# A graph layer's two-pass sort on one core: ranks per lane over units of four chunks, and lane masks made by ScalarE in PSUM

## The chip, the cores and the metric

The kernel runs on one core of a Trainium2 chip. The metric is the device time of one execution in microseconds, lower is better. Engines are named as in the profile: PE (matrix products; PEld is its weight load), DVE (vector), ACT (scalar activation), POOL (general purpose, which also issues the indirect DMAs), SP (DMA queue).

## What is computed

A graph neural network layer over N = 6250 nodes and E = 206250 edges, then a residual and a layer norm. Cut to what matters:

```python
xj = node_features[col]                      # gather per edge
m0 = ...xj, dist, r_vec, weights...          # message, 64 scalars
m1 = ...                                     # message, 32 vectors
agg = segment_sum(concat(m0, m1), row, n)    # sum over the edges of a row
u0, u1 = ...node_features, agg, weights...
x = layernorm(x + node_features + concat(u0, u1))
```

The sum over edges is done by one-hot products, block of 128 rows by block of 128 rows. For that the edges are first sorted by block of their row. This sort is what the change touches.

## The kernel before

The edges lie as 128 partitions by 1616 columns. Four columns are a chunk (404 chunks), and NB = 49 is the number of blocks of 128 nodes. The program has five stages, each engine with an instruction stream of its own, held together by semaphores alone; the order of work on each engine is the order in which its stream is written.

1. **Count.** DVE compares 16 columns at a time with the 49 block numbers (`mark_counted`, L954, 101 times), PE counts them by products with a column of ones (`count`, L1378). Beside it ACT and POOL split the edge attributes into three bf16 parts: ACT copies the attributes to bf16 (L640), POOL subtracts the copy from the attributes (L585), three copies and two subtractions over all 1616 x 4 values, each waiting for the one before.
2. **Tables.** After the counting DVE makes the low seven bits of the rows and the first part of the records (L966 to L970), splits the columns (L973, L975), and then a chain of small instructions on DVE and PE makes prefix sums and tables of where each chunk's edges of each block go.
3. **Rank pass.** For each unit of two chunks (202 units): DVE `mark` (L1052, one-hot of 8 columns over 49 blocks), PE `rank` (five products, the three in L1427 for the columns of a lane that come ahead, into one bank), DVE `pick` (L1060, the rank times the one-hot) and `place_` (L1066, the sum over the blocks). POOL spreads the offsets that the last product adds (`spread_offsets`, L593, for two units at once), ACT compares run numbers for each chunk (`compare_runs`, L658) and PE multiplies these by run steps (L1436, L1438). Between these, once per four units, a block of 128 nodes is turned by PE (`turn_nodes`, L1449), copied by ACT (`copy_nodes`, L665), multiplied by the weights (`multiply_nodes`, L1459 to L1463) and copied out by ACT (`copy_rows`, L673).
4. **Sort pass.** For each chunk: DVE makes one-hots of the run (`sort_operands`, L1118, L1120) and spreads the records under a lane mask (`spread_records`, L1123); ACT makes the other two one-hots (`take_off` L702, `compare_last` L710); PE multiplies (`sort`, L1495) and adds what the chunk before left (L1498); ACT copies the chunk's run index (L717) and the sorted records (L718, `copy_sorted`); POOL writes the records with an indirect DMA (L609). Once per four chunks DVE compares lanes (`compare_lanes`, L1107) and turns the result into the integer mask (`mask_lanes`, L1111).
5. **Edges.** Gather, products and layer norm (L622 on). The change doesn't touch it.

## Time and profile before

| | |
|---|---|
| three runs | 3548.85, 3549.37 (median), 3554.71 us |
| the profiled execution | 3534.0 us, span 3532.2 us |
| busy share PE, DVE, ACT, POOL | 86%, 89%, 82%, 66% |
| mean granted TensorE clock | 0.933 |

The span runs from the first to the last instruction of that execution; 1.8 us lie around it. Shares are of the whole span and hide that the stages have different limits; the stages are read one by one below. A row of the timeline gives start and length in us, engine, line, operation, tiles, and in brackets the idle time of the engine ahead of it with what ended it. A granted clock of 1.0 is the higher of TensorE's two levels (2.4 GHz), 0.5 the lower (1.2 GHz); a mean lies between.

### The profile page before, as it was taken

To read this page: it belongs to the slowest core of one execution; us is meant where nothing else is said; L and a number is where in the kernel's file an instruction comes from. 1 tells how busy PE (TensorE), PEld (TensorE's weight loads), DVE (VectorE), ACT (ScalarE), POOL (GpSimd) and SP (SyncE) were. 2 spreads that over 40 slices of the span, in tenths; PEclk is the share of its full clock that TensorE was granted. 3 is DMA by queue.
4 is the path that set the end of the run, shared out by engine and by line. 5 is a ranking of instruction groups with operands and counts; after the bars stand their busy time and mean duration, and the time that the engine had idled before them with its cause. 6 is when DMAs were issued, how large, how long until landed. Compare 5 with 4: busy or idle time off the path is not lost.

```text
span 3532.2 us, 86877 instructions
## 1 busy us (share of the span) xinstructions
PE 3032.1 (86%) x18620; PEld 2370.3 (67%) x18620; DVE 3133.7 (89%) x6632; ACT 2889.1 (82%) x10552; POOL 2343.4 (66%) x2242
## 2 busy tenths in 40 slices
PE   4699976777774778999999999999999999999977
PEld 4477743333334767888777877777787787778764
DVE  7699999999983446999999999999999999999978
ACT  5255569999994667999999999999999999999975
POOL 4011137777775777777777777777777777777760
PEclk9988977777777999999999999999999999999998
DMA  3011111111116666666666666666666666666671
GB/s 146 1 49 49 49 39 47 46 47 46 47 48 188 180 180 177 173 177 173 173 170 172 173 173 173 173 173 173 168 172 169 174 171 168 173 172 170 172 134 21
DMA packets 272736, 466.26 MB, mean 132 GB/s; under 512 B 156777, under 2 KB 181821, under 8 KB 272317
## 3 DMA queue, kind: packets, MB, share of 16 engines
q0 software_dynamic: 122496, 419.30, 43.7%
q1 hardware_dynamic: 149949, 44.44, 5.4%
q14 instruction: 275, 2.25, 0.2%
q8 instruction: 16, 0.26, 0.0%
HBM read 414.61 MB, written 48.97 MB: 131 GB/s over the span
## 4 chain that ended last, share of the span: by engine, by line
PE 29%; DVE 25%; issue 24%; DVEq 9%; POOL 8%; DMA 4%; SPq 1%; POOLq 1%; ACT 0%; ACTq 0%
PE psum L1518 6%; DVEq L1172 6%; POOL space L622 5%; DVE space L1237 5%; PE psum L1519 4%; PE psum L1521 3%; DMA space<-node_table,space 3%; PE psum L1555 3%; DVE space L1250 2%; DVE space L1176 2%; POOL edge_table L609 2%; PE psum L1427 2%; DVE space L954 2%; DVE space L1182 2%; DVE space L1222 1%
## 5 line engine op out<-in xcount | busy, mean ns | idle before, releaser
L622 POOL DMA_INDIRECT space<-node_table,space x1712 | 1810.3, 1057 | 575.1 <-issue 470.4
L1518 PE MATMUL psum<-space 128*128 128x192 f32 x3424 | 915.2, 350 | 203.8 <-DVE space L1193 203.4
L855 ACT ACTIVATE space<-psum,space 128x64 f32<-128x64 f32 x3136 | 708.6, 402 | 160.8 <-PE psum L1555 123.2
L1519 PE MATMUL psum<-space 128*128 128x160 f32 x3424 | 756.6, 303 | 0.0
L1518 PEld LDWEIGHTS psum<-space 128*128 128x128 f32 x3424 | 534.0, 195 | 292.8 <-DVE space L1176 194.2
L755 ACT ACTIVATE space<-space 128x160 f32<-128x160 f32 x1712 | 604.2, 455 | 142.0 <-DMA space<-node_table,space 119.0
L1521 PE MATMUL psum<-space 128*128 128x96 f32 x3424 | 620.7, 264 | 0.0
L1519 PEld LDWEIGHTS psum<-space 128*128 128x128 f32 x3424 | 616.1, 194 | 0.0
L1521 PEld LDWEIGHTS psum<-space 128*128 128x128 f32 x3424 | 568.9, 194 | 0.0
L769 ACT ACTIVATE space<-iota,space 128x128 f32<-128x128 f32 x1712 | 553.5, 419 | 0.0
L609 POOL DMA_INDIRECT edge_table<-xall x404 | 437.4, 1083 | 145.3 <-issue 125.3
L1555 PE MATMUL psum<-space 128*128 128x512 f32 x784 | 410.9, 607 | 0.0
L1237 DVE TENSOR_TENSOR space<-psum,space 128x1536 f32<-128x1536 f32 x196 | 395.0, 2016 | 0.1
L1495 PE MATMUL psum<-space,xall 128*128 128x256 bf16 x1616 | 327.3, 341 | 76.6 <-DVE space L1123 60.6
L1176 DVE TENSOR_TENSOR space<-space,psum 128x192 f32 x856 | 303.4, 354 | 82.2 <-issue 59.7
L1182 DVE TENSOR_TENSOR space<-space 128x384 f32<-128x384 f32 x428 | 237.9, 556 | 153.8 <-DMA space<-node_table,space 140.0
L1245 DVE TENSOR_REDUCE space<-space 128x48 f32<-128x3072 f32 x98 | 327.1, 3338 | 0.0
L593 POOL TENSOR_TENSOR space<-space 113x196 bf16<-113x196 f32 x101 | 60.4, 598 | 348.4 <-PE psum L1430 256.0
L777 ACT ACTIVATE space<-space 128x512 f32<-128x512 f32 x428 | 278.8, 651 | 0.0
L1123 DVE TENSOR_TENSOR space<-space 128x512 int32<-128x512 int32 x404 | 278.1, 688 | 0.0
L702 ACT ACTIVATE xall<-space,xall 128x128 bf16<-128x128 bf16 x808 | 274.8, 388 | 0.4 <-DVE xall L1100 0.4
L1495 PEld LDWEIGHTS psum<-space,xall 128*128 128x128 bf16 x1616 | 154.6, 115 | 170.2 <-DVE space L1123 99.3
(242 smaller groups left out, 5171.1 us busy)
## 6 DMA issues: line engine op xcount, KB each, us to landing
space<-node_table,space POOLq DMA_INDIRECT x1712
node_table<-space SPq DMA_DIRECT2D x48, 224.0 KB
edge_table<-space SPq DMA_DIRECT2D x8, 888.0 KB, 19.7
space<-edge_table SPq DMA_DIRECT2D x428, 16.0 KB
edge_table<-xall POOLq DMA_INDIRECT x404, 2.4
space<-in_x_dram SPq DMA_DIRECT2D x49, 80.0 KB, 1.9
xall<-in_x_dram SPq DMA_DIRECT2D x1, 3840.0 KB
out_dram<-space SPq DMA_DIRECT2D x49, 66.2 KB
```

Source lines behind the costliest of these rows:

```text
L609: g.indirect_dma_start(out=table, out_offset=bass.IndirectOffsetOnAxis(ap=index_now[k].bitcast(U32), axis=0), in_=sorted_words[k], in_offs ...
L622: g.indirect_dma_start(out=feat[r][:, j, :], out_offset=None, in_=nodes, in_offset=bass.IndirectOffsetOnAxis(ap=col_of[r][:, j:j + 1].bitc ...
L755: last = a.activation(feat[r][:, j, DIST_AT:DIST_AT + D], feat[r][:, j, DIST_AT:DIST_AT + D], ACT.Copy, scale=attr_of[r][:, j, 3:4])
L769: last = a.activation(row_off[r % 2][:, j, :], iota1[:, :], ACT.Abs, bias=minus_row[r][:, j:j + 1])
L855: last = a.activation(prod_ss[h][:, :, n2 * (BANK // S) + k], psum[:, n % SRING, k * S:(k + 1) * S], ACT.Copy, scale=agg0[p][:, at:at + 1])
L1176: v.tensor_tensor(to, to, psum[:, G_BANK + r % 2, h * SUMS:(h + 1) * SUMS], ALU.add).then_inc(s_added, 1)
L1237: v.tensor_tensor(to, spread(psum[:, U_BANK, :].rearrange("p (w k) -> p w k", k=V), 1, 3), spread(other, 2, BANK // V), ALU.mult).then_inc ...
L1495: last = t.matmul(to, hot_run[k][:, n, :], spread_pay[k][:, n, :], start=(n == 0), stop=(alone and n == TILES - 1))
L1518: t.matmul(to, hot[r][:, j, :], feat[r][:, j, 0:SUMS], start=(n == 0), stop=False, skip_group_check=True)
L1519: t.matmul(to[:, 0:D], hot[r][:, j, :], feat[r][:, j, DIST_AT:DIST_AT + D], start=False, stop=False, skip_group_check=True)
L1521: last = t.matmul(to[:, S:D], hot[r][:, j, :], r_t[r][:, j, :], start=False, stop=(n == HALF - 1), skip_group_check=True)
L1555: t.matmul(psum[:, n % SRING, :], (xs_high if n % 2 else xs_low)[p], w_ss[:, n // 2 * BANK:(n // 2 + 1) * BANK], start=True, stop=True).th ...
```

## The change

**Count stage.** The two large POOL subtractions and two of the three large ACT copies are gone. ACT makes the first part for all edges at once; the rest is cut into 101 pieces of 64 values a partition and done in the rank pass (POOL `take_first`, `take_second`, ACT `second_parts`, `third_parts`). The low bits of the rows are taken ahead of the count loop, and ACT makes the first part of the records. The column split moves to a place further down in DVE's chain. The zeros of one record part are set by POOL, ahead of the last two constants.

**Rank pass.** A unit is four chunks (16 columns), so there are 101. The rank inside a lane is no longer found by the three products of L1427: DVE counts once, ahead of the pass, how many earlier columns of the same lane and chunk have the same block (`same_lane`, three comparisons and two additions), and adds it to all places after the pass. `rank` is four products over one column of each chunk and one for the offsets, all into the same 4 x 49 sums; `pick` reads each of them four times. PE ranks unit u + 1 ahead of the run numbers of unit u, and these are one product of three columns per chunk in place of two. The node work stands at the end of each unit.

**Sort pass.** The mask is written by ACT into PSUM (two banks in turn), so that DVE's L1123 has one operand in SBUF and one in PSUM, and `mask_lanes` leaves DVE. The run index is copied once per four chunks.

Cut to its core:

```diff
-UNIT = 2 * TILES
+UNIT = 4 * TILES
...
-        index_now = [carve_x([1], I32) for _ in range(SLOTS4)]
+        index_now = [carve_x([SLOTS4], I32) for _ in range(2)]
...
+        lane_mask = [psum[:, 4 + h, 0:SLOTS4 * TILES * RUN].bitcast(I32).rearrange("p (t j) -> p t j", j=RUN) for h in range(2)]
...
+            g.memset(pay[:, :, 1], 0.0).then_inc(s_pays, 1)
             pool.wait_ge(s_const, 17)
...
-            for n in range(2):
-                pool.wait_ge(s_part, n + 1)
-                g.tensor_tensor(attr_s, attr_s, pay[:, :, ATTR_AT + n:PARTS:3], ALU.subtract).then_inc(s_rest, 1)
...
+            with pool.Fori(2, UNITS // 2) as i:
                 for r in range(2):
                     spread_offsets(i * 2 + r, r)
+                    take_first(i * 2 + r)
+                    take_second(i * 2 + r - 3)
...
+            def unit(u, r, n, first=False, parts=2):
+                for h in range(SLOTS4):
+                    compare_runs(u * SLOTS4 + h, r % 2 * 4 + h, first and r < 2)
+                    if r % 2 == 0 and h == 1 and n is not None and not (first and r == 0):
+                        copy_rows(n - 1, first and r == 2)
+                if r % 2 == 0 and n is not None and not (isinstance(n, int) and n >= NB):
+                    copy_nodes(n, first and r == 0)
+                if parts > 0:
+                    second_parts(u - 1)
+                if parts > 1:
+                    third_parts(u - 5)
...
+                if k == 0:
+                    a.activation(index_now[h], run_index[:, ds(c, SLOTS4)], ACT.Copy)
                 a.activation(sorted_pay[k], psum[:, k, 0:RUN * PARTS], ACT.Copy).then_inc(s_out, 1)
 
+            def mask_lanes(i, h, first=False):
+                act.wait_ge(s_inlane, i + 1)
+                if not first:
+
+                    act.wait_ge(s_hot, (i - 1) * SLOTS4)
+                a.activation(lane_mask[h], in_lane, ACT.Copy, scale=-1.0).then_inc(s_mask, 1)
...
-            v.memset(pay[:, :, 1], 0.0)
-            dve.wait_ge(s_v, 3)
-            v.scalar_tensor_tensor(out=pay[:, :, 0], in0=row_i, scalar=1.0, in1=is_real, op0=ALU.add, op1=ALU.mult).then_inc(s_rowpay, 1)
...
+            v.tensor_tensor(lane_count[:, :, 1:4], of_lane[:, :, 1:4], of_lane[:, :, 0:3], ALU.is_equal).then_inc(s_same, 1)
...
+            v.tensor_tensor(pos_i, pos_i, same_lane, ALU.add).then_inc(s_pos, 1)
...
-            def mask_lanes(i):
-                dve.wait_ge(s_inlane, i + 1)
-                v.tensor_scalar(lane_mask, in_lane, -1.0, None, ALU.mult).then_inc(s_mask, 1)
...
+                for n in range(TILES):
+                    t.matmul(bank, lower_b, of[:, :, n, :], start=(n == 0), stop=False, skip_group_check=True)
+                pe.wait_ge(s_diag, u + 1)
+                t.matmul(bank, ones_b[0:EDGES, :], diag[r % 2][0:EDGES], start=False, stop=True,
+                         skip_group_check=True).then_inc(s_ranked, 1)
...
+            def unit(u, r, n, first=False, last=False):
+                if not last:
+                    rank(u + 1, (r + 1) % 4, first and r < 3)
+                number_runs(u, r)
+                if n is not None:
+                    if r % 2 == 0:
+                        turn_nodes(n, first and r == 0)
+                    else:
+                        multiply_nodes(n, first and r == 1)
```

How the order moves, at three places. **ACT in the rank pass.** Before, one turn of the work on a block of nodes, eight chunks (L658 is `compare_runs`, L673 `copy_rows`, L665 and L666 `copy_nodes`):

```order
L658 ACTIVATE space<-iota,space 113x128 [waits run_indices_summed] x6
L673 ACTIVATE space<-psum 128x448 [waits node_products_ready]
L658 ACTIVATE space<-iota,space 113x128 [waits run_indices_summed] x2
L665 ACTIVATE space<-psum 64x128 [waits node_products_ready,nodes_turned]
L666 ACTIVATE space<-psum 96x128
L658 ACTIVATE space<-iota,space 113x128 [waits run_indices_summed] x4
```

Now, the same turn (L692 is `compare_runs`, L717 `copy_rows`, L709 and L710 `copy_nodes`, L697 `second_parts`, L702 `third_parts`):

```order
L692 ACTIVATE space<-iota,space 113x128 [waits run_indices_summed] x2
L717 ACTIVATE space<-psum 128x448 [waits node_rows_stored,node_products_ready]
L692 ACTIVATE space<-iota,space 113x128 [waits run_indices_summed] x2
L709 ACTIVATE space<-psum 64x128 [waits node_products_ready,nodes_turned]
L710 ACTIVATE space<-psum 96x128
L697 ACTIVATE space<-space 128x16x4 [waits first_rests_left]
L702 ACTIVATE space<-space 128x16x4 [waits second_rests_left]
L692 ACTIVATE space<-iota,space 113x128 [waits run_indices_summed] x4
L697 ACTIVATE space<-space 128x16x4 [waits first_rests_left]
L702 ACTIVATE space<-space 128x16x4 [waits second_rests_left]
```

Four attribute copies have come in, two of them between the copy of the turned nodes and the next four comparisons.

**PE in the rank pass.** Before, the last unit of a turn and the node products (L1425, L1427, L1430 are `rank`, L1436 and L1438 the run numbers, L1459 to L1463 `multiply_nodes`):

```order
L1425 MATMUL psum<-space 128x392 [waits chunk_marked]
L1427 MATMUL psum<-space 128x2x147
L1427 MATMUL psum<-space 128x2x98
L1427 MATMUL psum<-space 128x2x49
L1430 MATMUL psum<-space 128x392 [waits offsets_spread]
L1436 MATMUL psum<-space 128x2 [waits runs_compared]
L1438 MATMUL psum<-space 128x1
L1436 MATMUL psum<-space 128x2 [waits runs_compared]
L1438 MATMUL psum<-space 128x1
L1459 MATMUL psum<-space 128x64 [waits turned_nodes_copied]
```

Now, from the turning of a block (L1520, L1521) to its products (L1530 on); L1499 and L1501 are `rank` of the unit ahead, L1508 the run numbers:

```order
L1508 MATMUL psum<-space 128x3 [waits runs_compared] x4
L1520 MATMUL psum<-ident,space 64x128 [waits nodes_loaded,turned_nodes_copied]
L1521 MATMUL psum<-ident,space 96x128
L1499 MATMUL psum<-space 128x196 [waits ranks_picked,chunk_marked]
L1499 MATMUL psum<-space 128x196 x3
L1501 MATMUL psum<-space 128x196 [waits offsets_spread]
L1508 MATMUL psum<-space 128x3 [waits runs_compared] x4
L1530 MATMUL psum<-space 128x64 [waits node_rows_copied,turned_nodes_copied]
```

A block of nodes now takes two units of four chunks in place of four units of two, and each half of its work stands behind the run numbers of a whole unit.

**DVE in the sort pass.** Before, the end of a group of four chunks and its mask (L1118 and L1120 are `sort_operands`, L1123 `spread_records`, L1107 `compare_lanes`, L1111 `mask_lanes`):

```order
L1107 TENSOR_TENSOR space<-iota,space 128x256
L1118 TENSOR_SCALAR xall<-space,xall 128x128 x2
L1120 TENSOR_SCALAR xall<-space,xall 128x128
L1123 TENSOR_TENSOR space<-space 128x512
L1118 TENSOR_SCALAR xall<-space,xall 128x128 x2
L1120 TENSOR_SCALAR xall<-space,xall 128x128
L1123 TENSOR_TENSOR space<-space 128x512
L1111 TENSOR_SCALAR space<-space 128x256 [waits lanes_compared,sort_operands_ready]
```

Now (L1183 is `compare_lanes`, L1190 and L1192 `sort_operands`, L1195 `spread_records`):

```order
L1183 TENSOR_TENSOR space<-iota,space 128x256
L1190 TENSOR_SCALAR xall<-space,xall 128x128 x2
L1192 TENSOR_SCALAR xall<-space,xall 128x128
L1195 TENSOR_TENSOR space<-space,psum 128x512
L1190 TENSOR_SCALAR xall<-space,xall 128x128 x2
L1192 TENSOR_SCALAR xall<-space,xall 128x128
L1195 TENSOR_TENSOR space<-space,psum 128x512
```

The mask has left DVE; on ACT it stands behind the third chunk's `copy_sorted` of each group.

## Rows read from the trace of the kernel before

**Rows 1.** Windows by stage: us, busy us (x instructions) per engine, clock, DMA.

```profile
10.10:122.80 112.70, 74.23 (x800) 70.34 (x800) 84.92 (x101) 43.85 (x3) 29.63 (x2) 1.00 0.23 88
...
167.50:489.40 321.90, 300.60 (x2406) 227.92 (x2406) 297.85 (x607) 171.16 (x547) 59.39 (x99) 0.88 0.14 47
489.40:1065.20 575.80, 398.40 (x2019) 194.82 (x2019) 522.01 (x1825) 537.18 (x2021) 437.38 (x404) 0.77 0.14 46
```

**Rows 2.** Timeline of the count stage, DVE's comparisons and POOL's first subtraction.

```profile
28.65 1.23 DVE L954 TENSOR_TENSOR space<-space 128x784 bf16<-128x784 bf16 x2 [0.46 <-PE psum L1378]
29.33 14.41 POOL L585 TENSOR_TENSOR space<-space 128x6464 f32<-128x6464 f32 x1 [22.57 <-ACT space L640]
...
30.34 14.30 DVE L954 TENSOR_TENSOR space<-space 128x784 bf16<-128x784 bf16 x2 [0.46 <-PE psum L1378]
...
58.77 15.81 DVE L954 TENSOR_TENSOR space<-space 128x784 bf16<-128x784 bf16 x2 [0.46 <-PE psum L1378]
```

**Rows 3.** Timeline of DVE behind the count loop.

```profile
130.07 1.41 DVE L968 MEMSET space<- 128x1616 bf16 x1 [5.34 <-issue]
...
140.29 0.57 DVE L979 COPY xall<-psum 98x404 f32<-98x404 f32 x1
```

**Rows 4.** Timeline of the rank pass, `mark` at the start of two neighbouring units.

```profile
336.82 0.56 DVE L1052 TENSOR_TENSOR space<-space 128x392 bf16<-128x392 bf16 x1
...
338.24 0.78 DVE L1052 TENSOR_TENSOR space<-space 128x392 bf16<-128x392 bf16 x1
```

**Rows 5.** Timeline of the rank pass, two turns of the node work, PE and ACT.

```profile
332.25 0.43 PE L1459 MATMUL psum<-space 64*128 64x64 f32 x2
...
333.95 0.54 ACT L673 ACTIVATE space<-psum 128x448 f32<-128x448 f32 x1 [2.09 <-PE psum L1463]
...
334.36 0.28 PE L1449 MATMUL psum<-ident,space 128*64 128x128 f32 x1
...
334.98 0.26 ACT L665 ACTIVATE space<-psum 64x128 f32<-64x128 f32 x1
...
335.29 1.27 ACT L658 ACTIVATE space<-iota,space 113x128 bf16<-113x128 f32 x4
...
336.80 0.82 ACT L658 ACTIVATE space<-iota,space 113x128 bf16<-113x128 f32 x2 [0.24 <-PE psum L1438]
...
338.33 0.40 PE L1459 MATMUL psum<-space 64*128 64x64 f32 x2
...
340.64 0.54 ACT L673 ACTIVATE space<-psum 128x448 f32<-128x448 f32 x1 [3.02 <-PE psum L1463]
```

**Rows 6.** Groups by line, count stage: the attribute copies (mean ns of one behind the comma).

```profile
L640 ACT ACTIVATE space<-space 128x6464 bf16<-128x6464 f32 x3 | 43.9, 14617 | 42.4 <-POOL space L585 29.9 <-DMA space<-in_edge_attr_dram 12.6
```

**Rows 7.** Timeline of POOL in the sort pass, the last row behind DVE's end.

```profile
666.86 1.05 POOL L609 DMA_INDIRECT edge_table<-xall  x1 [0.30 <-issue]
668.21 1.25 POOL L609 DMA_INDIRECT edge_table<-xall  x1 [0.30 <-issue]
...
1063.00 0.96 POOL L609 DMA_INDIRECT edge_table<-xall  x1 [0.30 <-issue]
```

**Rows 8.** Timeline of DVE in the sort pass, one group of four chunks.

```profile
665.96 0.69 DVE L1123 TENSOR_TENSOR space<-space 128x512 int32<-128x512 int32 x1
666.78 0.29 DVE L1111 TENSOR_SCALAR space<-space 128x256 int32<-128x256 f32 x1
667.43 0.51 DVE L1118 TENSOR_SCALAR xall<-space,xall 128x128 bf16<-128x128 bf16 x2 [0.35 <-issue]
...
672.37 0.29 DVE L1111 TENSOR_SCALAR space<-space 128x256 int32<-128x256 f32 x1
```

**Rows 9.** Timeline of ACT in the sort pass, the index copy of two neighbouring chunks.

```profile
1052.65 0.20 ACT L717 ACTIVATE xall<-xall 128x1 int32 x1
...
1053.91 0.20 ACT L717 ACTIVATE xall<-xall 128x1 int32 x1
```

**Rows 10.** Groups by line, rank pass: `pick`, which has one operand in PSUM.

```profile
L1060 DVE TENSOR_TENSOR space<-psum,space 128x392 f32<-128x392 f32 x202 | 112.9, 559 | 24.1 <-PE psum L1430 23.3
```

More of the change, by code:

```diff
@@ L223, in gnn_kernel @@
         of_unit = [carve_s([UNIT, NB], BF16) for _ in range(4)]
-        picked = [carve_s([UNIT, NB]) for _ in range(2)]
         ones_row = carve_s([CHUNKS])
@@ L1136, in four_chunks @@
                         dve.wait_ge(s_mask, i + 1)
-                    spread_records(i * SLOTS4 + k, k)
+                    spread_records(i * SLOTS4 + k, k, h)
                     if k == 1 and not last:
                         compare_lanes(i + 1)
-                if not last:
-                    dve.wait_ge(s_hot, (i + 1) * SLOTS4)
-                    mask_lanes(i + 1)
-            four_chunks(0, first=True)
-            with dve.Fori(1, CHUNKS // SLOTS4 - 1) as i:
-                four_chunks(i)
-            four_chunks(CHUNKS // SLOTS4 - 1, last=True)
+            four_chunks(0, 0, first=True)
+            with dve.Fori(0, (CHUNKS // SLOTS4 - 3) // 2) as i:
+                for h in range(2):
+                    four_chunks(i * 2 + 1 + h, 1 - h)
+            four_chunks(CHUNKS // SLOTS4 - 2, 1)
+            four_chunks(CHUNKS // SLOTS4 - 1, 0, last=True)
             dve.wait_ge(s_sorted, CHUNKS)
@@ L1432, in rank @@
-                for h in range(2):
-                    c = u * 2 + h
-                    f = from_run[(2 * r + h) % 4][0:EDGES, :]
+                if not first or r > 1:
+                    pe.wait_ge(s_picked, u - 1)
+                for n in range(TILES):
[3 more added lines that the diff above has]
+                         skip_group_check=True).then_inc(s_ranked, 1)
@@ L1435, in rank, with number_runs @@
+            def number_runs(u, r):
+                for h in range(SLOTS4):
+                    c = u * SLOTS4 + h
                     pe.wait_ge(s_from, c + 1)
[L1436 to L1439 removed]
+                    t.matmul(at_run[:, ds(c * 4, 3)], from_run[r % 2 * 4 + h][0:EDGES, :],
+                             steps[0:EDGES, ds(c, 1), :].rearrange("p o n -> p (o n)"),
+                             start=True, stop=True, skip_group_check=True).then_inc(s_index, 1)
@@ L1464, in multiply_nodes @@
                          skip_group_check=True).then_inc(s_nm, 1)
[L1466 to L1480 removed]
+            def unit(u, r, n, first=False, last=False):
[7 more added lines that the diff above has]
+                        multiply_nodes(n, first and r == 1)
+            rank(0, 0, first=True)
+            for r in range(4):
+                unit(r, r, r // 2, first=True)
+            with pe.Fori(1, NB // 2) as i:
+                for r in range(4):
+                    unit(i * 4 + r, r, i * 2 + r // 2)
+            for u in range(NB // 2 * 4, UNITS):
+                unit(u, u % 4, u // 2 if u // 2 < NB else None, last=(u == UNITS - 1))
             pe.wait_ge(s_picked, UNITS)
```

282 lines of the change are left out of this document (154 added, 128 removed).

## The prediction, made before the changed kernel was run

> **What bounds the kernel now.** I read the windows by stage first, then inside each stage the timeline of the engine that is never idle, and last the rows of the engine that holds it up. The window rows [rows 1] give 112.7 us of counting, 321.9 us of rank pass and 575.8 us of sort pass (with some 5 us of hand-over ahead of it and 4 us of POOL's tail behind). The edge stage, 2467 us, isn't touched and is taken as unchanged.
>
> In the *count stage* the rows to see are two instructions of DVE of 14.30 and 15.81 us, where two of the same kind take 1.23 us together [rows 2]. Each starts just behind a POOL subtraction (14.41 us for the first) and ends with it: the two engines exclude each other here, and DVE's comparison stands still for the whole of POOL's instruction.
>
> In the *rank pass* DVE is busy 297.85 of 321.9 us and PE 300.60 [rows 1]. A unit takes DVE 1.42 us when nothing holds it (336.82 to 338.24, [rows 4]); 202 units at that pace are 287 us, so some 35 us are waits. The node work comes round every 6.1 us at the best (332.25 to 338.33, [rows 5]), just over four units of DVE.
>
> In the *sort pass* POOL is the engine that never waits: every idle time ahead of its DMAs is the 0.30 us of its own issue [rows 7]. Its instruction takes 0.96 us once DVE has ended, but 1.05 to 1.25 us while DVE works [rows 7]; DVE in turn loses time to POOL, its pair at L1118 taking 0.51 us behind a pause of 0.35 us [rows 8]. The two go round together in 5.59 us per four chunks (666.78 to 672.37, [rows 8]), 1.40 us per chunk, against 0.96 + 0.30 = 1.26 us that POOL alone would need. ACT needs 1.26 us per chunk too [rows 9].
>
> **The change part by part.** All sums are against the profiled execution of 3534.0 us; the median of the three runs lies 15.4 us higher, and the forecast is the median plus the change.
>
> *The POOL lock in the count stage goes:* (14.30 - 1.23) + (15.81 - 1.23) = 27.7 us. The low bits of the rows now stand ahead of the loop, one pass over 1616 values, about 1.0 us (a memset over as many took 1.41, [rows 3]). Together **-26.7 us**. ACT's remaining copies, 14.6 us [rows 6] and the record part, lie beside some 85 us of comparisons; were that cover gone they would still be done before the tables are.
>
> *DVE behind the loop:* from the end of counting at 122.8 [rows 1] to the copy at 140.29 [rows 3] lie 17.5 us, of which 5.34 us are idle time that waits for nothing the profile shows. The work is removed, to ACT and POOL, or moved; the idle time I leave. **-12.2 us**, with bounds -17.5 (the idle time goes too) and -10 (the column split, two passes of about 1 us, costs its full price at its new place; I take 0, since DVE's chain there alternates with PE).
>
> *POOL's memset ahead of the last constants* is waited for by DVE: 1616 values, 1.4 us as on DVE [rows 3] up to 3.7 us at the 2.26 ns per value of ACT's strided copy (14617 ns for 6464, [rows 6]). It only writes, so it is nearer the first: **+1.6 us**.
>
> *The lane counts:* a memset and passes over 1212, 808, 808, 404 and 404 values. At 0.56 us for 392 [rows 4] that is about 0.15 us and 1.04 ns per value, 6.0 us in all. The memset and the first, 2.8 us, stand in front of a wait for PE's products; the rest counts: **+3.1 us** (bounds 0 and 6.0).
>
> *Behind the rank pass* one more pass over 1616 values (1.8 us), one over 404 (0.6) and the first mask on ACT (0.3) stand on the path: **+2.7 us**.
>
> *The rank pass.* DVE's three instructions per unit grow from 392 to 784 values: 1.42 us becomes 1.42 + 3 x 0.41 = 2.64 us, 267 us for 101 units, 20 us less than before. PE's columns per four chunks fall from 2 x 1372 to 980. But a turn of the node work now takes two units, and its steps stand one behind the other through PE and ACT, at full clock: from `turn_nodes` to `copy_nodes` 0.62 (334.36 to 334.98), the two copies 0.31 (to 335.29), two attribute copies 0.66, four comparisons 1.27, hand-over and last product 0.4, the node products up to `copy_rows` 1.70 (332.25 to 333.95), `copy_rows` and two comparisons 1.13 (333.95 to 334.98 and 0.1 for the last one's end), hand-over and last product 0.4: 6.49 us [rows 5]. An attribute copy is 64 strided values: between the 0.29 us spacing of the 128-column comparisons and that plus 64 x 2.26 ns = 0.44; I take 0.33. The hand-overs are between 0.2 and 0.7 us (337.62, the end of a pair of comparisons, to 338.33). At the lower clock the node products take 2.31 us (338.33 to 340.64) and the PE parts of the rest some 0.15 more: 7.25 us. The clock granted was 0.88 in the rank pass, with PE busy 93%, and 0.77 in the sort pass, with PE busy 69% [rows 1]. PE will pause as in the sort pass, so I take 0.77, which is 54% of the time at 2.4 GHz: 6.84 us per turn. 48 turns are 328 us, with 3.5 us of start and 9.5 us of end 341 us: **+19 us**. So DVE waits for PE, and the smaller product count buys nothing. POOL's subtractions come beside `mark`: a `mark` that meets POOL takes 0.78 in place of 0.56 [rows 4], and at most one POOL instruction, 0.60 us (59.39 us for 99, [rows 1]). Two of those, 1.2 us, fit into the 6.84 - 5.28 = 1.56 us that DVE is idle per turn, so they cost nothing; without that cover, 101 x 0.6 = 61 us.
>
> *The sort pass.* `mask_lanes` leaves DVE: from L1123 at 665.96 to L1118 at 667.43 lie 1.47 us, of which the 0.69 of L1123 stay at most; 0.35 of loop branch comes back once in eight chunks. DVE's group is at most 5.59 - 0.78 + 0.17 = 4.98 us, 1.25 per chunk, for the first time under POOL's 1.26. An engine that is the faster of two that exclude each other ends up waiting behind the slower and no longer delays it. ACT loses three of four index copies (0.20 us each at most, about 0.1 past overlap) and gains a mask of about 0.3 us per group: 1.26 as before. Three engines within 2% of each other, each handing to the next, don't reach the floor: I take 1.30 us per chunk between 1.26 and 1.40, 404 x 0.10 = **-40 us** (bounds -57 and 0).
>
> Sum: -26.7 - 12.2 + 1.6 + 3.1 + 2.7 + 19 - 40 = -52 us, so 3549 - 52 = **3497 us**.
>
> **The rivals.** *The rank pass goes at DVE's pace.* If the node turn is shorter than two units of DVE (5.28 us), the pass takes 267 + 8 = 275 us, 66 us less than I have: 3431. For it: DVE was near its own pace in most units before. Against: the terms above, each from a row, leave 1.2 us to be found.
>
> *The sort pass stays at 1.40 us per chunk.* If L1123 gets slower by its PSUM operand, or ACT's mask makes DVE wait, DVE stays slower than POOL and both go on delaying each other: 3537. From 0.02 us more per chunk on, DVE is back over POOL. `pick`, with an operand in PSUM, takes 559 ns for 392 values [rows 10], and `mark`, all in SBUF, 0.56 us [rows 4], which speaks against it. The Trainium skill (VectorE: DVE Perf Modes, section on the TRN2 errata) gives VectorE a fixed cost of 58 cycles from SBUF and 120 from PSUM at 0.96 GHz; by that figure, an estimate, L1123 would take 65 ns more and this rival would hold. The rows show no such difference, and where they differ the measurement decides.
>
> *The node turn makes it slower.* The other terms come to -71.5 us; a rank pass of 321.9 + 71.5 = 393 us cancels them, which is a turn of (393 - 13) / 48 = 7.9 us. It needs the lower clock throughout (7.25) and attribute copies of 0.66 us in place of 0.33. At 8.3 us the time is 3568. The bound on the copies, 0.44, speaks against.
>
> *The lock is only moved.* If POOL's pieces, 101 x 2 subtractions beside the offsets, each stop a `mark` and the node turn doesn't cover them, the first rival costs 61 us more: 3492, and the gain of the count stage is paid back.
>
> **How the numbers follow.** A measurement of this kernel tells differences from about 0.2%, 7 us. Forecast (3475 to 3520) 0.47; DVE's pace 0.15; sort pass unchanged 0.20; slower by the node turn 0.07; lock moved 0.05; mixtures 0.06. The likeliest case gives 3497. The range reaches from the first rival to the second with the open bounds of the rank pass on top, 3430 to 3545. Faster by over 0.2%: the forecast, the first and fourth rival and most of the second, 0.86; within 0.2% 0.06; slower 0.08.
>
> **What would show it.** In the new profile: no DVE instruction over 2 us in the count stage, which ends near 98 us; the rank pass 330 to 350 us long, `pick` idle before it behind PE by 0.5 us or more per unit, ACT waiting for the node products at `copy_rows`; in the sort pass L609 at a mean near 1.0 us (1.08 before: 437.38 us for 404, [rows 1]) and a spacing near 1.30. The prediction is wrong if DVE shows no wait in the rank pass, or if L609 keeps its length, or if a new idle time of several us stands at `spread_records` behind the mask.

## The result and the profile after the change

The changed kernel takes 3520.45 us (median of five runs, 3519.18 to 3526.52) against 3549.37 (five runs, 3547.35 to 3554.71): the medians are 29 us apart, where 52 had been forecast. The ratio estimated from the runs is 0.9931, with a 95% interval of 0.9912 to 0.9949: faster, by 0.5 to 0.9%. The profiled execution took 3519.2 us, its span is 3517.4. Windows by stage of the changed kernel (us, busy us and instructions of PE, PEld, DVE, ACT, POOL, then clock and DMA), in the order counting, tables, rank pass, sort pass:

```profile
16.50:101.50 85.00, 74.27 (x800) 70.35 (x800) 58.01 (x103) 21.50 (x2) 0.00 (x0) 1.00 0.23 88
101.50:132.90 31.40, 16.94 (x38) 7.25 (x37) 21.68 (x53) 15.89 (x10) 1.95 (x4) 1.00 0.00 0
132.90:523.30 390.40, 304.48 (x1497) 245.16 (x1497) 271.54 (x304) 198.84 (x749) 143.40 (x299) 1.00 0.12 39
523.30:1056.00 532.70, 384.15 (x2019) 185.47 (x2019) 492.80 (x1726) 518.62 (x1819) 393.81 (x404) 0.85 0.15 50
```

Against [rows 1] counting has lost 27.8 us and the sort pass is shorter, but the rank pass has grown from 321.9 to 390.4 us, and counting starts at 16.50 in place of 10.10. Timeline of the start, changed kernel (start, length, engine, line; in brackets the idle time ahead and what ended it):

```profile
6.17 6.83 POOL L586 MEMSET space<- 128x1616 bf16 x1
...
13.21 0.23 DVE L991 CAST space<-space 128x128 bf16<-128x128 f32 x1 [8.55 <-POOL xall L591]
...
16.50 1.04 DVE L1014 TENSOR_TENSOR space<-space 128x784 bf16<-128x784 bf16 x2
```

The memset explains the late start (e9 below, without it, starts at 10.10): DVE waits 8.55 us for the constants behind it. Timeline of the rank pass, changed kernel, one turn of the node work. L1530 to L1534 are `multiply_nodes`, L717 `copy_rows`, L1131 `pick`, L1520 `turn_nodes`, L709 `copy_nodes`, L697 `second_parts`, L692 `compare_runs`, L1508 the run numbers:

```profile
302.62 0.66 PE L1530 MATMUL psum<-space 64*128 64x64 f32 x2
...
304.81 0.58 PE L1534 MATMUL psum<-space 96*128 96x96 f32 x2
...
305.18 0.86 PE L1499 MATMUL psum<-space 128*128 128x196 bf16 x4
305.52 0.54 ACT L717 ACTIVATE space<-psum 128x448 f32<-128x448 f32 x1 [2.70 <-PE psum L1534]
...
306.24 0.97 DVE L1131 TENSOR_TENSOR space<-psum,space 128x784 f32<-128x784 f32 x1 [2.49 <-PE psum L1501]
...
307.23 0.39 PE L1520 MATMUL psum<-ident,space 128*64 128x128 f32 x1
...
307.87 0.27 ACT L709 ACTIVATE space<-psum 64x128 f32<-64x128 f32 x1 [1.23 <-PE psum L1521]
...
308.20 0.34 ACT L697 ACTIVATE space<-space  x1
...
308.62 1.28 ACT L692 ACTIVATE space<-iota,space 113x128 bf16<-113x128 f32 x4
...
310.33 0.18 PE L1508 MATMUL psum<-space 113*128 x1 [0.16 <-issue]
...
310.56 0.66 PE L1530 MATMUL psum<-space 64*128 64x64 f32 x2
```

One turn is 310.56 - 302.62 = 7.94 us, and each step in it waits for the one above. The five products take 2.90 us up to `copy_rows`, where [rows 5] had 1.70 and 2.31. The clock column reads 1.00 for the whole pass, yet the four products of 196 columns at 305.18 stand (0.86 - 0.37) / 3 = 0.163 us apart (0.37 is one of them alone, the mean of L1499): 1.2 columns per ns, PE's lower level. DVE loses 2.49 us at `pick` once per turn. The group by line for the whole pass has 118.9 us of idle time there, 118.8 of it behind PE:

```profile
L1131 DVE TENSOR_TENSOR space<-psum,space 128x784 f32<-128x784 f32 x101 | 98.0, 970 | 118.9 <-PE psum L1501 118.8
```

Groups by line in the sort pass of the changed kernel, 540 to 1030 us (busy us, mean ns of one, idle time ahead). L764 is `copy_sorted`, L771 `mask_lanes`, L763 the index copy:

```profile
L764 ACT ACTIVATE xall<-psum 128x256 bf16<-128x256 f32 x381 | 142.8, 375 | 2.8 <-DMA edge_table<-xall 2.8
L771 ACT ACTIVATE psum<-space 128x256 int32<-128x256 f32 x96 | 37.1, 386 | 0.0
L763 ACT ACTIVATE xall<-xall 128x4 int32 x95 | 19.8, 209 | 0.3 <-DMA edge_table<-xall 0.3
L1195 DVE TENSOR_TENSOR space<-space,psum 128x512 int32<-128x512 int32 x381 | 258.1, 677 | 33.9 <-ACT psum L771 33.8
L638 POOL DMA_INDIRECT edge_table<-xall x381 | 371.3, 975 | 120.1 <-issue 88.6 <-ACT xall L764 31.5
```

POOL's writes are down from a mean of 1.083 us (437.38 us for 404, [rows 1]) to 0.975 and come every 1.289 us (535.33 to 1055.95 for 404; 1.403 before). Now DVE waits for ACT's mask, POOL in part for ACT's copies, and ACT for nobody: 3.1 us in 490. ACT sets the pace (tested in e7 and e10). The mask in PSUM doesn't slow `spread_records`: 677 ns here, 688 before the change.

### The profile page after: what moved, and what is told of

Its sections match the earlier page's. It is cut to its first block, busy times and chain, and to the rows that moved or that the text cites. A ratio compares the mean times of both kernels' runs of the same rounds, so it can differ in the third digit from the quotient of the medians.

```text
span 3517.4 us, 83900 instructions
## 1 busy us (share of the span) xinstructions
PE 3007.9 (86%) x17711; PEld 2364.6 (67%) x17711; DVE 3046.3 (87%) x6235; ACT 2877.3 (82%) x10551; POOL 2367.9 (67%) x2443
## 3 DMA queue, kind: packets, MB, share of 16 engines
q14 instruction: 237, 1.94, 0.2%
## 4 chain that ended last, share of the span: by engine, by line
DVE 25%; PE 25%; issue 22%; DVEq 9%; ACT 6%; POOL 6%; DMA 4%; ACTq 1%; SPq 1%; POOLq 0%
DVEq L1245 7%; PE psum L1592 5%; DVE space L1310 5%; POOL space L657 4%; PE psum L1593 4%; DVE space L1323 3%; PE psum L1595 3%; DVE space L1249 3%; PE psum L1629 2%; ACT xall L747 2%; DVE space L1255 2%; DVE space L1318 2%; DVE space L1266 2%; POOL edge_table L638 2%; DMA space<-node_table,space 2%
## 5 line engine op out<-in xcount | busy, mean ns | idle before, releaser
L638 POOL DMA_INDIRECT edge_table<-xall x404 | 393.8, 975 | 139.4 <-issue 95.0
L1255 DVE TENSOR_TENSOR space<-space 128x384 f32<-128x384 f32 x428 | 235.6, 550 | 149.5 <-DMA space<-node_table,space 135.8
L1195 DVE TENSOR_TENSOR space<-space,psum 128x512 int32<-128x512 int32 x404 | 273.7, 677 | 35.4 <-ACT psum L771 35.3
L1261 DVE TENSOR_TENSOR space<-space 128x384 f32<-128x384 f32 x428 | 236.1, 552 | 0.0
L1569 PEld LDWEIGHTS psum<-space,xall 128*128 128x128 bf16 x1616 | 146.4, 111 | 130.3 <-issue 55.6
```

The source lines that it names most:

```text
L638: g.indirect_dma_start(out=table, out_offset=bass.IndirectOffsetOnAxis(ap=index_now[h][:, k:k + 1].bitcast(U32), axis=0), in_=sorted_words ...
L1569: last = t.matmul(to, hot_run[k][:, n, :], spread_pay[k][:, n, :], start=(n == 0), stop=(alone and n == TILES - 1))
```

## The experiments

All but e8 start from the changed kernel; e9, e11 and e12 hold e1's edit too. e1, e9 and e11 were run four or five times, the others once. Spans of stages come from the profiled execution of each. Ahead of the sort pass, stages of the changed kernel that an edit doesn't touch repeat within 0.2 us, but the rank pass of e9, e11 and e12 is 1.3 to 1.5 us longer than e1's. The edge stage, which no edit touches, takes between 2448 and 2459 us, so a total from one run says little about differences under some 10 us.

**e1, the node work ahead of the run numbers on PE.**

```diff
-                number_runs(u, r)
                 if n is not None:
...
                         multiply_nodes(n, first and r == 1)
+                number_runs(u, r)
```

> The changed kernel with one thing moved: on PE, turn_nodes and multiply_nodes stand ahead of number_runs in each unit, so that the node products no longer wait for four comparisons on ACT. The changed kernel's rank pass takes 390 us, 7.94 us per turn of two units. Theory A (the miss is the turn of the node work through PE and ACT, one step behind the other): four comparisons and the hand-over, 1.9 us, and the run numbers ahead of turn_nodes, about 0.6 us, leave the turn; it falls to about 5.4 us, which is DVE's own pace of 5.28 or PE's own work of 304/49 = 6.2 us at its present pace: rank pass 275 to 315 us, total 75 to 115 us below the changed kernel. Theory B (POOL's subtractions beside DVE and PE hold the pass up, whatever the order on PE): rank pass stays within 370 to 395 us.

Measured: 3408.85 us against 3545.22 of the kernel before on the same chip, ratio 0.962 (0.9588 to 0.9652). The rank pass takes 277.2 us, all else is as it was. Window of e1's rank pass:

```profile
132.90:410.00 277.10, 262.70 (x1497) 225.66 (x1497) 276.76 (x304) 198.59 (x749) 141.97 (x299) 0.51 0.16 55
```

Group by line of `pick` in e1's rank pass:

```profile
L1131 DVE TENSOR_TENSOR space<-psum,space 128x784 f32<-128x784 f32 x101 | 97.0, 961 | 0.3 <-PE psum L1501 0.2
```

DVE is busy throughout. Theory A holds: 113 us hang on where two calls stand, though not one instruction is added or dropped. PE still works at its lower level (the products take 2.8 to 2.9 us in 47 of 49 turns), now beside DVE.

**e2, filler on PE.**

```diff
+                if not last:
+                    for q in range(6):
+                        t.matmul(psum[:, 7, 128:256], lower_b, lower_b, start=True, stop=True, skip_group_check=True)
                 number_runs(u, r)
```

> The changed kernel with six products of 128 columns more on PE in each unit, into columns that nobody reads, ahead of number_runs, where PE waits for ACT's comparisons some 0.6 us. Theory A: the node products take 2.9 us per turn because PE works at its lower level in the whole rank pass; 196 columns take 165 ns there. If the filler brings PE to its higher level for most of the pass, the node products fall to about 1.7 us and the turn from 7.94 to about 6.5 to 6.8 us: rank pass 320 to 340 us, in spite of more work. Theory C (the pace of PE is not what sets the turn): the rank pass stays at 390 us or grows by up to 0.6 us per unit, 390 to 450 us.

Measured: 3492.53 us, rank pass 359.5 us in spite of 600 products more. The clock column now reads 0.66 over the pass. Timeline of e2, the first product of three turns and the last product of two:

```profile
305.08 0.66 PE L1530 MATMUL psum<-space 64*128 64x64 f32 x2
...
307.27 0.58 PE L1534 MATMUL psum<-space 96*128 96x96 f32 x2
...
313.05 0.40 PE L1530 MATMUL psum<-space 64*128 64x64 f32 x2
314.23 0.36 PE L1534 MATMUL psum<-space 96*128 96x96 f32 x2
319.73 0.40 PE L1530 MATMUL psum<-space 64*128 64x64 f32 x2
```

A turn whose products run at the lower level takes 7.97 us (305.08 to 313.05), one at the higher level 6.68 (313.05 to 319.73). Over the pass 18 turns at the higher level average 6.71 us and 19 at the lower 7.93; 9 change within, and the first and the last are shorter (5.21 and 5.55). So the level is worth 1.22 us per turn, and theory C falls. The higher level was reached only in part, so the size expected of the pass was missed by 20 us.

**e3, the attribute copies of an even unit moved behind the odd one.**

```diff
-                    second_parts(u - 1)
...
-                    third_parts(u - 5)
+                if r % 2 == 1:
+                    for d in range(2):
...
+                            second_parts(u - 2 + d)
...
+                            third_parts(u - 6 + d)
```

> The changed kernel with the two attribute copies of an even unit moved on ACT to the end of the odd unit behind it, where ACT waits 2.7 us for the node products; so copy_nodes is followed at once by the four comparisons. Theory A: the copies' 0.42 us leave the turn of 7.94 us: rank pass 390 - 48 x 0.42 = 370 us, total 20 us below the changed kernel. Theory B (POOL's subtractions set the pace): no gain, or a loss, since POOL then gets its copies later: 390 to 400 us.

Measured: 3500.92 us, rank pass 372.1: 18.3 us less. Window of e3's rank pass:

```profile
132.90:504.90 372.00, 304.23 (x1497) 244.96 (x1497) 271.95 (x304) 195.84 (x749) 142.36 (x299) 1.00 0.12 41
```

Theory A again, and a second step of the chain priced.

**e4, POOL's memset behind the two selections.**

```diff
-            g.memset(pay[:, :, 1], 0.0).then_inc(s_pays, 1)
             pool.wait_ge(s_const, 17)
...
             g.affine_select(out=residual_v, in_=residual_v, pattern=[[-1, 3], [-3, V]], compare_op=ALU.is_equal, fill=0.0,
                             base=0, channel_multiplier=1).then_inc(s_const, 1)
+            g.memset(pay[:, :, 1], 0.0).then_inc(s_pays, 1)
```

> The changed kernel with POOL's memset of a record part (1616 strided values, 6.83 us in the changed kernel's trace) moved behind the two selections that complete the constants. If all of it lies on the path to the first comparison of the count stage, that comparison starts about 6.8 us earlier, near 9.7 us in place of 16.5, and the total falls by 5 to 7 us. Rival: something else lets DVE start (the first edges by DMA), and the gain is under 3 us.

Measured: 3521.42 us, counting starts at 16.62. Nothing is gained, as the rival had it, but not for its reason. Timeline of e4:

```profile
6.72 6.84 POOL L592 MEMSET space<- 128x1616 bf16 x1
6.81 6.82 DVE L991 CAST space<-space 128x128 bf16<-128x128 f32 x1 [2.15 <-POOL xall L590]
6.95 6.75 DVE L992 CAST space<-iota 128x128 bf16<-128x128 f32 x1
```

DVE starts at once, but its 0.23 us cast lasts until POOL's memset ends: the exclusion of [rows 2] at another place. The Trainium skill (SBUF — State Buffer, section SBUF: two separate sides) has the port pair of the two as an exclusive lock held for a whole instruction, which this row bears out.

**e5, e6, e7, e13, e14, parts of the sort pass undone.** e5 puts the mask into SBUF, e6 lets DVE write it at its old place, e7 copies the index for each chunk; e13 is e5 and e6, e14 all three. Of e5, e6 and e7:

```diff
-        lane_mask = [psum[:, 4 + h, 0:SLOTS4 * TILES * RUN].bitcast(I32).rearrange("p (t j) -> p t j", j=RUN) for h in range(2)]
+        lane_mask = [w[:, 0:SLOTS4 * TILES * RUN].bitcast(I32).rearrange("p (t j) -> p t j", j=RUN) for w in count_words]
...
-                            mask_lanes(i + 1, 1 - h)
...
+                if not last:
+                    dve.wait_ge(s_hot, (i + 1) * SLOTS4)
+                    mask_lanes(i + 1, 1 - h)
...
-                if k == 0:
-                    a.activation(index_now[h], run_index[:, ds(c, SLOTS4)], ACT.Copy)
+                a.activation(index_now[h][:, k:k + 1], run_index[:, ds(c, 1)], ACT.Copy)
```

> The changed kernel with the lane mask written by ACT into SBUF (the place of the count stage's one-hots, no longer used) in place of PSUM; everything else as it is. The changed kernel's sort pass takes 520.6 us, 1.289 us per chunk, with POOL's writes at a mean of 975 ns. Theory A (the prediction's: the gain comes from one instruction less on DVE, where its operand lies doesn't matter): spacing 1.28 to 1.30, writes near 975 ns, total unchanged within 5 us. Theory D (the operand in PSUM is what lets POOL run beside DVE): the writes go back towards 1083 ns, spacing 1.35 to 1.40, total 25 to 45 us above the changed kernel.

> The changed kernel with the lane mask written by DVE again, at its old place in the order, still into PSUM. Theory A: DVE's group of four chunks grows by the mask and its wait, 0.3 to 0.8 us, DVE is again slower than POOL, the two delay each other: spacing 1.36 to 1.42, sort pass 550 to 573 us, total 30 to 50 us above the changed kernel. Theory D (the operand in PSUM is the cause): POOL's writes stay near 975 ns and the spacing at 1.29 to 1.33, total at most 15 us above.

> The changed kernel with the run index copied by ACT for every chunk again, three copies more per four chunks. ACT is busy 518.6 of 532.7 us in the changed kernel's sort pass. If ACT sets the pace there, each copy of 0.2 us comes on top: 0.6 us per four chunks, less overlap, spacing 1.36 to 1.44, total 30 to 60 us above the changed kernel. Rival (POOL sets the pace, as the prediction has it, 0.96 + 0.30 = 1.26 us): at most 0.05 us per chunk, total up to 20 us above.

> The changed kernel with the lane mask written by DVE at its old place, and into SBUF as before the change; the index is still copied once per four chunks. With the mask by DVE into PSUM the spacing was 1.347 us and POOL's writes took 962 ns; with the mask by ACT into SBUF 1.300 us and 987 ns. Theory F (the mutual delay needs both: DVE without a pause and all its operands in SBUF): POOL's writes go back to 1050 to 1090 ns and the spacing to 1.38 to 1.40. Theory G (what lengthens POOL's writes before the change is the number of DVE's instructions, or ACT's index copies): writes under 1000 ns, spacing about 1.35 to 1.36.

> The changed kernel with all three parts of the sort pass undone: mask by DVE into SBUF, index copied by ACT for every chunk. If the three parts are all there is, the spacing is that of the kernel before, 1.40 us, POOL's writes near 1083 ns, the sort pass near 567 us. Rival (what stands around the sort pass, the place of the run indices or the clock, has a share): spacing under 1.38.

Measured: the total of the profiled execution, the sort pass from first to last write, and the mean of a write:

| | total us | sort pass us | per chunk us | POOL write ns |
|---|---|---|---|---|
| changed | 3519.18 | 520.6 | 1.289 | 975 |
| e5 mask by ACT, SBUF | 3526.57 | 525.1 | 1.300 | 987 |
| e6 mask by DVE, PSUM | 3541.97 | 544.2 | 1.347 | 963 |
| e7 index per chunk | 3541.63 | 539.5 | 1.335 | 1006 |
| e13 mask by DVE, SBUF | 3545.83 | 547.3 | 1.355 | 1035 |
| e14 all three undone | 3543.99 | 547.6 | 1.355 | 1040 |
| before | 3534.0 | 566.7 | 1.403 | 1083 |

Groups by line, first of e6, then of e13 (L1194 and L1195 are `spread_records`):

```profile
L1194 DVE TENSOR_TENSOR space<-space,psum 128x512 int32<-128x512 int32 x364 | 247.3, 679 | 0.0
L638 POOL DMA_INDIRECT edge_table<-xall x363 | 349.2, 962 | 141.0 <-issue 109.3 <-ACT xall L764 31.7
```

```profile
L1195 DVE TENSOR_TENSOR space<-space 128x512 int32<-128x512 int32 x364 | 250.0, 687 | 0.0
L639 POOL DMA_INDIRECT edge_table<-xall x361 | 374.1, 1036 | 116.3 <-issue 94.2 <-ACT xall L765 22.1
```

With the mask by DVE, DVE never waits at `spread_records`, and where the mask lies shows in POOL's writes: with it in SBUF they are stretched to a mean of 1036 ns, in PSUM not. The same section of the Trainium skill counts a DVE instruction with two SBUF inputs, against a GpSimd one that reads SBUF, among those that take the lock; these two rows agree. The traces show it write by write. Timeline of e6, then of e13, a write that starts while `spread_records` runs:

```profile
550.20 0.68 DVE L1194 TENSOR_TENSOR space<-space,psum 128x512 int32<-128x512 int32 x1
550.57 0.96 POOL L638 DMA_INDIRECT edge_table<-xall  x1 [0.54 <-issue]
```

```profile
558.36 0.69 DVE L1195 TENSOR_TENSOR space<-space 128x512 int32<-128x512 int32 x1
558.61 1.26 POOL L639 DMA_INDIRECT edge_table<-xall  x1 [0.30 <-issue]
```

Of 214 such writes in e6 none takes over 1.03 us (mean 957 ns); in e13 it is 50 of 52 (mean 1276), in the kernel before 97 of 99. The mask's own instruction counts too: of the writes that start beside `mask_lanes`, 70 of 86 are over 1.03 us with its output in SBUF (e13), none of 57 in PSUM (e6). In the changed kernel and in e7 all but one of the writes over 1.03 us start beside `compare_lanes`, whose operands both lie in SBUF (68 and 69 writes); that is why e7's mean is 1006 ns with the mask in PSUM.

Against the expectations: e5 is theory A's, at the edge of its range. e6 lies between its two, POOL's writes as in D, the spacing between the two ranges. e7's 1.335 us is less than the 1.36 expected of ACT's pace and within the rival's 0.05 us per chunk, so the number alone doesn't decide; ACT's idle time of 2.9 us in 490 and e10 do. e13 has G's spacing, with writes nearer to F's. In e14 the rival holds.

For the time the place is worth little, 3 to 5 us (e13 against e6, e5 against the changed kernel). The engine of the mask is worth 23.6 us (e6). The index copies cost 18.9 us where ACT sets the pace (e7), nothing where DVE does (e14 against e13). And e14 is not the pass of before: 19.1 us are left. What still differs in it is the loops of DVE, ACT and POOL, twice as long. DVE's pauses without a releaser ahead of the first `sort_operands` line are 30.4 us in the profile of before (399 chunks) and 16.0 in e14's (361). Some 12 us of the 19 may be that; no run changes the loops alone, so it isn't shown.

**e8, the kernel before with its two large POOL subtractions cut to 16 columns.**

```diff
-                g.tensor_tensor(attr_s, attr_s, pay[:, :, ATTR_AT + n:PARTS:3], ALU.subtract).then_inc(s_rest, 1)
+                g.tensor_tensor(attr_s[:, 0:UNIT, :], attr_s[:, 0:UNIT, :], pay[:, 0:UNIT, ATTR_AT + n:PARTS:3], ALU.subtract).then_inc(s_rest, 1)
```

> The kernel before, whose two POOL subtractions in the count stage take 16 of the 1616 columns only (it leaves out the second and third parts of the other columns' attributes); nothing else is changed. Theory A (DVE's comparison stands still for the whole of a large POOL instruction): no DVE instruction of the count stage over 2 us, the stage falls from 112.8 to about 85.1 us, total 27.7 us below the kernel before. Rival (the comparisons wait for something else that POOL's instructions only hide): the stage falls by less than 10 us.

Measured: 3519.70 us. Counting runs from 10.09 to 94.88 us, 28.0 less, and no comparison is over 0.57 us. Timeline of e8 at the place where [rows 2] have 14.30 us:

```profile
30.34 1.23 DVE L954 TENSOR_TENSOR space<-space 128x784 bf16<-128x784 bf16 x2 [0.46 <-PE psum L1378]
```

Theory A: the lock is shown by itself. The rank pass, whose program is that of before, takes 340.4 us here at a clock of 0.78, against 321.9 at 0.88 [rows 1].

**e9, e1 with the zeros by ACT.**

```diff
-            g.memset(pay[:, :, 1], 0.0).then_inc(s_pays, 1)
...
+            a.activation(pay[:, :, 1], row_i, ACT.Copy, scale=0.0).then_inc(s_pays, 1)
             a.activation(pay[:, :, 0], row_i, ACT.Relu, bias=1.0).then_inc(s_rowpay, 1)
```

> The kernel of the first experiment (node work ahead of the run numbers on PE), with the zeros of the record part written by ACT beside the count stage in place of POOL ahead of it. Behind the selections POOL's memset held up a DVE cast for 6.8 us, so theory A (POOL's memset and DVE's work exclude each other, ACT's doesn't touch DVE): the count stage starts near 10 us in place of 16.5, its length stays at 85.0 us, and the total falls by 6 to 7 us against the first experiment, to about 3399 to 3405 us. Rival (any engine's strided write of 1616 values delays DVE): the stage grows by the 3 to 7 us of ACT's instruction, and nothing is gained.

Measured: 3403.31 us (against 3547.31 of the kernel before: ratio 0.9599, 0.9572 to 0.9626), counting from 10.10 to 95.13 us. Timeline of e9:

```profile
12.04 1.03 DVE L1014 TENSOR_TENSOR space<-space 128x784 bf16<-128x784 bf16 x2
12.09 7.09 ACT L671 ACTIVATE space<-space 128x1616 bf16<-128x1616 int32 x1 [10.01 <-DVE space L1019]
```

ACT needs the same 7 us, and DVE's comparisons beside it keep their length: theory A.

**e10, the indices by DVE.**

```diff
-                if k == 0:
-                    a.activation(index_now[h], run_index[:, ds(c, SLOTS4)], ACT.Copy)
...
+                    if k == 0:
...
+                        v.tensor_copy(index_now[h], run_index[:, ds(i * SLOTS4, SLOTS4)]).then_inc(s_now, 1)
```

> The changed kernel with the run indices of four chunks copied by DVE in place of ACT. In the sort pass of the changed kernel ACT is idle 3 us of 520, DVE waits 35 us for ACT's mask. Theory E (ACT sets the pace of the sort pass, 1.289 us per chunk, and POOL with 0.96 + 0.30 = 1.26 stands just behind): a copy of 0.21 us per four chunks leaves ACT, spacing 1.26 to 1.28, total 4 to 12 us below the changed kernel. The prediction's view (POOL sets the pace): the spacing stays at 1.289, or grows by what DVE's copy adds.

Measured: 3508.49 us, sort pass 513.9 us, 1.272 per chunk. Theory E: the pace was ACT's. The next bound is POOL's:

```profile
L640 POOL DMA_INDIRECT edge_table<-xall x386 | 369.6, 957 | 121.5 <-issue 116.4 <-ACT xall L764 5.0
```

0.957 + 121.5 / 386 = 1.272 us, nearly all of it its own.

**e11, the edits of e1, e9 and e10 together.**

> The first experiment, the zeros by ACT and the indices by DVE together. If the three gains lie in three stages and add up: rank pass 277 us, count stage from about 10 us, sort pass as in the experiment with the indices by DVE; total 3390 to 3405 us, 3.9 to 4.4 per cent below the kernel before. Rival: something given back, total 3410 us or more.

Measured: 3393.06 us (3388.73 to 3394.75) against 3547.31 of the kernel before, ratio 0.9572 (0.955 to 0.9595). Counting starts at 10.08, the rank pass takes 278.5 us, the sort pass 514.7. The gains add up, and this version beats both kernels.

**e12, e9 with POOL's attribute pieces cut to one column** (`take_second` alike).

```diff
-                g.tensor_tensor(attr_s[:, cols, :], attr_s[:, cols, :], pay[:, cols, ATTR_AT:PARTS:3], ALU.subtract).then_inc(s_rest1, 1)
+                one = ds(d * UNIT, 1)
+                g.tensor_tensor(attr_s[:, one, :], attr_s[:, one, :], pay[:, one, ATTR_AT:PARTS:3], ALU.subtract).then_inc(s_rest1, 1)
```

> The kernel with the node work ahead and the zeros by ACT, whose POOL subtractions in the rank pass take one of the 16 columns of a unit only (it leaves out the second and third parts of the other columns' attributes); it asks what POOL's pieces cost DVE where DVE has no idle time. In the first experiment one mark per turn takes 1.18 in place of 0.96 us. Theory: 48 x 0.22 = 11 us, rank pass 277 to about 266 us. The price that the prediction gave without cover, 101 x 0.6 = 61 us, would make it 216 us, under DVE's own pace of 267. Rival (POOL's pieces cost nothing, the long mark has another cause): 277 us.

Measured: 3402.95 us, rank pass 278.7 as in e9. The rival holds: the size of the pieces costs the pass nothing. Pieces of one column are still there, so the price of having them at all isn't tested here. Timeline of e12 (L598 is `take_first`, L610 `spread_offsets`, L1124 `mark`):

```profile
253.58 0.51 POOL L610 TENSOR_TENSOR space<-space 113x196 bf16<-113x196 f32 x1
253.79 1.13 DVE L1124 TENSOR_TENSOR space<-space 128x784 bf16<-128x784 bf16 x1
254.05 0.93 POOL L598 TENSOR_TENSOR space<-space  x1
```

The long `mark` meets the offsets, which POOL had before the change too; the piece of four values, 0.20 us elsewhere, waits for `mark`. So it is over the whole pass: all 46 marks over 1.03 us meet the offsets and the piece behind them. Their mean is 1128 ns, in e9, with pieces of 64 values, 1189 for 48. What the marks of e9 take beyond 0.96 us comes to 11 us in all: pieces and offsets together stretch `mark` by no more than that.

## Why the prediction was right and wrong

The direction held, the size didn't: one term of seven failed badly, a small one too. Against the profiled execution of before, in us:

| step | forecast | measured | from |
|---|---|---|---|
| POOL lock in counting | -26.7 | -27.8 | 112.8 to 85.0; alone -28.0 (e8) |
| DVE behind the loop | -12.2 | -16.5 | end of counting to the copy: 17.4 to 0.9 |
| POOL's memset | +1.6 | +6.4 | start at 16.50 for 10.09 |
| lane counts | +3.1 | +3.1 | last table entry to `mark`: 8.1 to 11.25 |
| behind the rank pass | +2.7 | +3.0 | 9.06 to 12.02 |
| rank pass | +19 | +68.6 | 321.9 to 390.4 |
| sort pass | -40 | -46.1 | 566.7 to 520.6 |
| the rest | 0 | -5.5 | POOL's tail and edges |
| sum | -52.5, given as -52 | -14.8 | |

The runs differ by 29 us, the profiled executions by 14.8, because that of before was 15.4 us below its median. The rank pass of before varies with PE's clock (321.9 us here, 340.4 in e8), that of the changed kernel doesn't, so this is the likely place of the difference; other runs of before were not traced.

**The rank pass** is where the forecast failed: the sentence "At the lower clock the node products take 2.31 us" and the choice of 0.77 for the clock. The mechanism was right: DVE waits at `pick` behind PE, ACT at `copy_rows`, the turn sets the pace (e1, e3). So was the turn at full clock: 6.49 forecast, 6.71 in the 18 turns of e2. But the row of 2.31 us was not one of the lower level. The window of the kernel before around it shows a mean of the two:

```profile
338.30:341.00 2.70, 2.67 (x13) 2.35 (x14) 2.14 (x5) 0.36 (x1) 0.29 (x1) 0.62 0.00 0
```

The first three of its products still ran at the higher level (0.40, 0.38, 0.41 us where e2's slow turn has 0.66, 0.63, 0.58). The true figure is 2.90. And PE was not at 2.4 GHz for 54% of the time but for none of it: in all 49 turns the products take 2.8 to 2.9 us. Put into the prediction's own sum, 2.90 in place of 2.31 gives a turn of 7.11 us and a pass of 354, 13 us more; the lower level throughout gives 7.84 and 389, another 35. Measured were 390.4. Step by step the turn of 7.94 us is: products 2.90 (1.70 forecast at full clock), `copy_rows`, two comparisons and hand-over 1.71 (1.53), `turn_nodes` to `copy_nodes` 0.64 (0.62), the two copies 0.33 (0.31), attribute copies 0.42 (0.66, too dear), four comparisons and hand-over 1.94 (1.67). That is the rival "the node turn makes it slower" at its own threshold of 7.9 us, by another way: the copies it needed at 0.66 us each weren't slow, the lower level was. It had 0.07. The total still fell because all the rest gave -83.4 us in place of -71.5, 5.5 of it in stages that the change doesn't touch.

**The memset**: "It only writes, so it is nearer the first" failed. The bounds, 1.4 to 3.7, both missed. A row nearer to the outcome stood right behind the 1.41 us that were taken [rows 3], in the timeline of the kernel before: DVE's own pass into the same records.

```profile
131.11 7.12 DVE L970 SCALAR_TENSOR_TENSOR space<-space 128x1616 bf16<-128x1616 int32 x1
```

**DVE behind the loop**: the 5.34 us of idle time that "waits for nothing the profile shows" went too, so the far bound, -17.5, was nearly met. The column split costs nothing at its new place, as taken.

**The sort pass** came out at 1.289 us per chunk (1.30 forecast) and POOL's mean at 0.975 (near 1.0). Of the reason half stands. DVE does wait now, and POOL's writes are nearly at their floor. But that ACT stays at "1.26 as before" was wrong. Two neighbouring rows had been read; over the pass ACT was busy 537.18 us for 404 chunks [rows 1], 1.33 us each, and it still is 1.28 (518.62). With three copies fewer and a mask more it is the engine that never waits (e7, e10), so the right number came in part by luck. Of its signs of being wrong one is there in a weak form: new idle time at `spread_records` behind the mask, 33.8 us in 490, some 0.35 us per mask. That DVE and POOL delay each other whenever DVE is the slower is refuted by e6: POOL's writes are stretched where they start beside a DVE instruction on operands in SBUF as `spread_records` had them before (e13). The pause of 0.35 us that was read as DVE's loss to POOL is the one that the prediction itself calls a loop branch further down. Its halving was counted there: 0.18 us per four chunks, 18 us per pass. The 19.1 us that e14 leaves are of that size, but not taken apart.

**POOL's pieces** cost next to nothing, as forecast: in the changed kernel `mark` takes a mean of 967 ns, one of 101 over 1.03 us. The price without cover was wrong: in e9 the idle time of DVE is gone, and pieces and offsets together stretch `mark` by 11 us at most, not 61 (e12).

## What to carry to other kernels

Work that goes in turns through two engines is priced by its whole chain, and an independent piece that stands ahead of a link is part of the chain: moving two calls on PE ahead of the run numbers was worth 113 us, four times the change. Take a duration at a given clock only from a row whose own products all run at it, by their length; a mean between the levels marks a change inside its window. Don't price a strided write by one fast row: of four rows of this kind of write here three take about 7 us and one 1.41. Before moving such a write, look for what it stops beside it.

## What was unexpected of the hardware

The clock column can read 1.00 where PE runs at 1.2 GHz. In the changed kernel's trace the first change of the clock is recorded at 538 us, and ahead of it the column shows 1.00. In e9 it shows 1.00 over the rank pass and in e1 0.51, with the same PE busy time (264.7 and 262.7 us) and the same node products. The spacing of equal products is the surer sign. The Trainium skill (TensorE: Matmul & The Clock Gate, section Seeing it yourself) warns that these records are unreliable; this trace agrees. The same page of the Trainium skill (section Back-to-back issue gap) gives the gap at the lower level as columns divided by 1.2 GHz, by an estimate 163 ns for 196 columns; the 163 ns above agree. In e1 PE is busy 95% of the pass and stays at the lower level, while before the change it was busy 93% and at the higher one for most of the time; what would have raised it there, no run shows; in e2 more products did so in part.

A pass that writes 1616 two-byte values, one per record of 32 bytes, takes 6.83 us on POOL, 7.09 on ACT and 7.12 on DVE, whichever engine does it; only DVE's memset into the same records takes 1.41.
